# Double-buffered layer norm, constant loads moved to a later stage, and merged mask-table loads in a transformer layer

## The diff under test

There are four parts. The loads of seven constant vectors, 144 of 160 small DMAs of the start, move behind the barrier that ends attention (s_g1 stays). The barrier between the bias table and the norm goes. The norm has two buffers of each kind, and is written as load, statistics, rows and apply, with the load and the statistics of the next block put ahead of the apply of this one. The key tiles are in falling order, so that the masks of a head load with three DMAs in place of eight, and the wait for them moves from TensorE to VectorE's multiply.

```diff
@@ key tiles
-    J = sorted(Jset)
+    J = sorted(Jset, reverse=True)
@@ constants, and the same loads on qC2 ahead of the output projection
-        DA(qC, lambda s, c=c: s.dma_start(s_g2[:, c:c + 1], g2v.ap()[c * 128:(c + 1) * 128].unsqueeze(1)))
-        DA(qC, lambda s, c=c: s.dma_start(s_s3[:, c:c + 1], s3v.ap()[c * 128:(c + 1) * 128].unsqueeze(1)))
-    for c in range(32):
-        DA(qC, lambda s, c=c: s.dma_start(s_s1[:, c:c + 1], s1v.ap()[c * 128:(c + 1) * 128].unsqueeze(1)))
...
+    qC2 = DS("qC2")
+    for c in range(8):
+        DA(qC2, lambda s, c=c: s.dma_start(s_g2[:, c:c + 1], g2v.ap()[c * 128:(c + 1) * 128].unsqueeze(1)))
...
+    qc2_q = qC2.n
@@ bias table
-    barrier()
+    g_read_done = (gme_ms, gtab_q)
     stg.close()
@@ norm
-    for blk in range(NB):
-        prev_v = vC.n
-        DA(qX0, lambda s, cslice=cslice: s.dma_start(x323[:, :, :], xTv[:, :, cslice]),
-           waits=[(vC, prev_v)])
-        DW(wXB, lambda g, cslice=cslice: g.dma_start(xb3[:, :, :], xTv[:, :, cslice]),
-           waits=[(vC, prev_v)])
...
+    def p0_load(blk):
+        p = blk & 1
+        gw = [(sC, g_read_done[0]), (qG, g_read_done[1])] if blk == 0 else []
+        DA(qX0[p], lambda s, cslice=cslice, p=p: s.dma_start(
+            s_x32[p][:, :].rearrange("p (c t) -> p c t", c=8), xTv[:, :, cslice]),
+           waits=[(vC, p0["apl_v"][p])] + gw)
+        DW(wXB[p], lambda g, cslice=cslice, p=p: g.dma_start(
+            s_xb[p][:, :].rearrange("p (c t) -> p c t", c=8), xTv[:, :, cslice]),
+           waits=[(vC, p0["sq_v"][p]), (tM, p0["stat_tm"][p])] + gw)
...
+    p0_load(0)
+    p0_stats(0)
+    for blk in range(NB):
+        if blk + 1 < NB:
+            p0_load(blk + 1)
+        p0_rows(blk)
+        if blk + 1 < NB:
+            p0_stats(blk + 1)
+        p0_apply(blk)
@@ masks
-        for jj in range(NJ):
-            def mdma(s, h=h, jj=jj):
-                off = 127 - 128 * J[jj]
-                src = bass.AP(d_grep, h * 128 * GL + off, [[GL - 1, 128], [1, 128]])
-                return s.dma_start(MT4[:, h, jj, :], src)
-            DA(qMT, mdma, waits=[(qG, grep_q)])
+        for (i0, stp, cnt_) in _offset_runs(_offs_mt):
+            def mdma(s, h=h, i0=i0, stp=stp, cnt_=cnt_):
+                src = bass.AP(d_grep, h * 128 * GL + _offs_mt[i0],
+                              [[GL - 1, 128], [stp, cnt_], [1, 128]])
+                return s.dma_start(MT4[:, h, i0:i0 + cnt_, :], src)
+            DA(qMT, mdma, waits=[(qG, grep_q)] if h == 0 else ())
@@ attention
-        fw = [...] + ([(qMT, mt_q), (qQT[bi], st_p2["qld"][bi])] if h == 0 else [])
+        fw = [...] + ([(qQT[bi], st_p2["qld"][bi])] if h == 0 else [])
...
-              waits=[(sC, e_ms)] + ([(tM, st_p2["av_done_t"][par])] if hx == 0 else []))
+              waits=[(sC, e_ms), (qMT, mt_q)] +
+                    ([(tM, st_p2["av_done_t"][par])] if hx == 0 else []))
```

More of the change, by code:

```diff
@@ L96, in build_nc @@
         Jset.add((127 - o) // 128)
-    J = sorted(Jset)
+    J = sorted(Jset, reverse=True)
     NJ = len(J)
-    assert J[0] >= -HT and NJ % 4 == 0
+    assert min(J) >= -HT and NJ % 4 == 0
     GL = ((OMAX + 256 + 511) // 512) * 512
@@ L224, in build_nc @@
         DA(qC, lambda s, c=c: s.dma_start(s_g1[:, c:c + 1], g1v.ap()[c * 128:(c + 1) * 128].unsqueeze(1)))
-        DA(qC, lambda s, c=c: s.dma_start(s_g2[:, c:c + 1], g2v.ap()[c * 128:(c + 1) * 128].unsqueeze(1)))
-        DA(qC, lambda s, c=c: s.dma_start(s_s3[:, c:c + 1], s3v.ap()[c * 128:(c + 1) * 128].unsqueeze(1)))
-    for c in range(32):
-        DA(qC, lambda s, c=c: s.dma_start(s_s1[:, c:c + 1], s1v.ap()[c * 128:(c + 1) * 128].unsqueeze(1)))
-        DA(qC, lambda s, c=c: s.dma_start(s_s2[:, c:c + 1], s2v.ap()[c * 128:(c + 1) * 128].unsqueeze(1)))
-        DA(qC, lambda s, c=c: s.dma_start(s_sh1[:, c:c + 1], sh1v.ap()[c * 128:(c + 1) * 128].unsqueeze(1)))
-        DA(qC, lambda s, c=c: s.dma_start(s_sh2[:, c:c + 1], sh2v.ap()[c * 128:(c + 1) * 128].unsqueeze(1)))
     DA(qC, lambda s: s.dma_start(s_cv[:, :], c_cv.ap()))
@@ L237, in build_nc @@
       waits=[(qC, consts_q)])
+    st0 = ExitStack()
+    s_xa = sb("s_xa", [128, 8 * TOT], BF16, st0, side="right")
+    xa3 = s_xa[:, :].rearrange("p (c t) -> p c t", c=8)
     qG = DS("qG")
@@ L263, in build_nc @@
     grep_q = qG.n
-    barrier()
+    g_read_done = (gme_ms, gtab_q)
     stg.close()
-    st0 = ExitStack()
-    s_xa = sb("s_xa", [128, 8 * TOT], BF16, st0, side="right")
-    xa3 = s_xa[:, :].rearrange("p (c t) -> p c t", c=8)
     st0b = ExitStack()
[L271 to L279, removed]
+    s_x32 = [sb("s_x320", [128, 8 * 512], F32, st0b, side="right"),
+             sb("s_x321", [128, 8 * 512], F32, st0b, side="right")]
+    s_xb = [sb("s_xb0", [128, 8 * 512], BF16, st0b, side="right"),
+            sb("s_xb1", [128, 8 * 512], BF16, st0b, side="right")]
+    s_xnb = [sb("s_xnb0", [128, 8 * 512], BF16, st0b, side="right"),
+             sb("s_xnb1", [128, 8 * 512], BF16, st0b, side="right")]
+    p_s1 = [ps("p_s1a", [1, 512], F32, st0b), ps("p_s1b", [1, 512], F32, st0b)]
+    p_s2 = [ps("p_s2a", [1, 512], F32, st0b), ps("p_s2b", [1, 512], F32, st0b)]
     p_b1 = ps("p_b1", [128, 512], F32, st0b)
@@ L288, in row @@
         return s_row[:, i * 512:(i + 1) * 512]
[L290 to L294, removed]
-    for blk in range(NB):
-        cslice = slice(blk * 512, (blk + 1) * 512)
-        prev_v = vC.n
-        DA(qX0, lambda s, cslice=cslice: s.dma_start(x323[:, :, :], xTv[:, :, cslice]),
-           waits=[(vC, prev_v)])
-        xq = qX0.n
-        DW(wXB, lambda g, cslice=cslice: g.dma_start(xb3[:, :, :], xTv[:, :, cslice]),
-           waits=[(vC, prev_v)])
-        wq = wXB.n
-        V(lambda v: v.tensor_mul(s_xnb[:, :], s_xb[:, :], s_xb[:, :]),
-          waits=[(wXB, wq), (qXN, prev_xn_store)])
+    qX0 = [DS("qX00"), DS("qX01")]
@@ new lines, in build_nc @@
+    wXB = [DS("wXB0"), DS("wXB1")]
+    qXN = [DS("qXN0"), DS("qXN1")]
+    p0 = {
+        "apl_v": [0, 0], "sq_v": [0, 0], "stat_tm": [0, 0], "statevac_v": [0, 0],
+        "xq": [0, 0], "wq": [0, 0], "xnst": [0, 0], "bc_ms": 0, "stat_ms": [0, 0],
+    }
+    def p0_load(blk):
+        p = blk & 1
+        cslice = slice(blk * 512, (blk + 1) * 512)
+        gw = [(sC, g_read_done[0]), (qG, g_read_done[1])] if blk == 0 else []
+        DA(qX0[p], lambda s, cslice=cslice, p=p: s.dma_start(
+            s_x32[p][:, :].rearrange("p (c t) -> p c t", c=8), xTv[:, :, cslice]),
+           waits=[(vC, p0["apl_v"][p])] + gw)
+        p0["xq"][p] = qX0[p].n
+        DW(wXB[p], lambda g, cslice=cslice, p=p: g.dma_start(
+            s_xb[p][:, :].rearrange("p (c t) -> p c t", c=8), xTv[:, :, cslice]),
+           waits=[(vC, p0["sq_v"][p]), (tM, p0["stat_tm"][p])] + gw)
+        p0["wq"][p] = wXB[p].n
@@ L306, in build_nc, with p0_stats @@
+    def p0_stats(blk):
+        p = blk & 1
+        xb3 = s_xb[p][:, :].rearrange("p (c t) -> p c t", c=8)
+        sq3 = s_xnb[p][:, :].rearrange("p (c t) -> p c t", c=8)
+        V(lambda v, p=p: v.tensor_mul(s_xnb[p][:, :], s_xb[p][:, :], s_xb[p][:, :]),
+          waits=[(wXB[p], p0["wq"][p]), (qXN[p], p0["xnst"][p])])
         sq_ms = vC.n
+        p0["sq_v"][p] = sq_ms
         for c in range(8):
-            T(lambda t, c=c: t.matmul(p_s1[:, :], s_onescb[:, :], xb3[:, c, :],
-                                      start=(c == 0), stop=(c == 7)),
-              waits=[(wXB, wq), (vC, stat_evac_v)] if c == 0 else ())
+            T(lambda t, c=c, p=p, xb3=xb3: t.matmul(p_s1[p][:, :], s_onescb[:, :], xb3[:, c, :],
+                                                    start=(c == 0), stop=(c == 7)),
+              waits=[(wXB[p], p0["wq"][p]), (vC, p0["statevac_v"][p])] if c == 0 else ())
@@ L311, in build_nc @@
         for c in range(8):
-            T(lambda t, c=c: t.matmul(p_s2[:, :], s_onescb[:, :], sq3[:, c, :],
-                                      start=(c == 0), stop=(c == 7)),
+            T(lambda t, c=c, p=p, sq3=sq3: t.matmul(p_s2[p][:, :], s_onescb[:, :], sq3[:, c, :],
+                                                    start=(c == 0), stop=(c == 7)),
               incs=[(tM, 1)] if c == 7 else (),
               waits=[(vC, sq_ms)] if c == 0 else ())
-        stat_ms = tM.n
-        V(lambda v: v.tensor_copy(row(0), p_s1[:, :]), waits=[(tM, stat_ms)])
@@ L318, in build_nc, with p0_rows @@
-        V(lambda v: v.tensor_copy(row(1), p_s2[:, :]))
-        stat_evac_v = vC.n
+        p0["stat_ms"][p] = tM.n
+        p0["stat_tm"][p] = tM.n
+    def p0_rows(blk):
+        p = blk & 1
+        V(lambda v, p=p: v.tensor_copy(row(0), p_s1[p][:, :]),
+          waits=[(tM, p0["stat_ms"][p]), (tM, p0["bc_ms"])])
+        V(lambda v, p=p: v.tensor_copy(row(1), p_s2[p][:, :]))
+        p0["statevac_v"][p] = vC.n
         V(lambda v: v.tensor_scalar_mul(row(0), row(0), 1.0 / D))
@@ L342, in build_nc, with p0_apply @@
           incs=[(tM, 1)])
-        bc_ms = tM.n
-        for c in range(8):
[L345 to L348, removed]
```

(50 more changed lines are left out.)

## The program it belongs to

```python
xn = _layernorm(x, axis=-1)
x = x + attn(xn) + ffn(xn)
# attn: rmsnorm, q/k/v (D=1024, H=16), attention over 44 fixed offsets back in time
#   (0..32, 48, 64, 96, 128, 192, ..., 1024, 1536) with a bias for each offset and head,
#   times a sigmoid gate, @ w_out, + residual; rmsnorm; silu(x@wg)*(x@wu) @ wd; + residual
# ffn: h = silu(x@w1*s1) * (x@w2*s2)        # 1024 -> 4096
#      h = gelu(h@h1*sh1); h = gelu(h@h2*sh2)   # 4096 -> 4096, twice
#      return h@w3*s3                       # 4096 -> 1024
```

## Baseline

| what | value |
|---|---|
| time, median of 2 runs | 5161.78 us (5160.76 to 5162.81) |
| the profiled execution's own time | 5149.26 us |
| its span | 5147.7 us |
| TensorE matmul busy | 4110.2 us (80%) |
| VectorE busy | 1069.6 us (21%) |
| ScalarE busy | 617.0 us (12%) |
| the chain that ended last, by engine | PE 76%, DMA 11%, DVE 6%, SyncE's queue 2% |
| granted clock, mean of the core | 0.844 |

### Profiler output for the unedited kernel

The page is one execution under the profiler, slowest core; times in us unless marked ns, Lnnn a source line. Parts: engine busy times, 40 slices in busy tenths (PEclk is TensorE's granted clock), DMA queues, the critical chain, the costliest instruction groups (busy, mean ns, idle before and its releaser), DMA issues.

```text
span 5147.7 us, 53936 instructions; the slowest of 8 cores (5116.6 to 5147.7 us)
## 1 busy us (share of the span) xinstructions
PE 4110.2 (80%) x20226; PEld 1877.9 (36%) x20226; DVE 1069.6 (21%) x2261; ACT 617.0 (12%) x802; POOL 194.0 (4%) x159
## 2 busy tenths in 40 slices
PE   0111376749999964877989899999998989999999
PEld 0000132324444521433434344444443434444444
DVE  0344322436666643012002000000010200000001
ACT  0000001024444400200011000000002000000000
POOL 0000000000000000000001000000000100000000
PEclk9755688855555566989999999999999999999999
DMA  3422223120000033021356665565685576666667
GB/s 41 88 65 66 49 43 72 17 40 21 15 21 21 16 92 83 20 45 35 100 102 77 83 82 73 75 82 70 79 143 90 70 90 71 77 79 71 79 80 141
DMA packets 496352, 343.12 MB, mean 67 GB/s; under 512 B 67123, under 2 KB 458292, under 8 KB 494052
## 3 DMA queue, kind: packets, MB, share of 16 engines
q0 software_dynamic: 384176, 219.69, 33.6%
q1 hardware_dynamic: 111924, 119.98, 8.4%
HBM read 513.56 MB, written 53.61 MB: 110 GB/s over the span
## 4 chain that ended last, share of the span: by engine, by line
PE 76%; DMA 11%; DVE 6%; SPq 2%; issue 2%; ACT 2%; DVEq 0%; ACTq 0%; POOLq 0%
PE p L950 47%; PE p_B L603 4%; PE p_B L612 4%; PE p_gm L398 3%; PE p_f L884 3%; PE p_f L853 3%; PE p_f L834 3%; DMA s_xb<-xT 2%; PE p_av L651 2%; PE p_gm L460 2%; PE p_o L764 1%; DMA d_grep<-d_gtab 1%; DMA s_hs<-h1T 1%; DMA s_w<-wqkv 1%; SPq L503 1%
## 5 line engine op out<-in xcount | busy, mean ns | idle before, releaser
L950 PE MATMUL p<-s_hb,s_hs 128*128 128x512 bf16 x6144 | 1334.4, 380 | 45.4 <-DMA s_hs<-w1T 17.8
L950 PE MATMUL p<-s_ha,s_hs 128*128 128x512 bf16 x5120 | 1108.5, 380 | 41.6 <-DMA s_hs<-h1T 38.9
L950 PEld LDWEIGHTS p<-s_hb,s_hs 128*128 128x128 bf16 x6144 | 600.6, 98 | 779.2 <-issue 65.5
L950 PEld LDWEIGHTS p<-s_ha,s_hs 128*128 128x128 bf16 x5120 | 501.3, 98 | 648.8 <-issue 47.3
L1008 DVE SCALAR_TENSOR_TENSOR s_oo<-p,s_s,s_rr 128x1024 f32<-128x1024 f32 x16 | 20.5, 1284 | 1997.8 <-PE p L950 1905.8
L623 ACT ACTIVATE s_E<-p_B 128x512 bf16<-128x512 f32 x512 | 305.7, 597 | 419.2 <-PE p_B L612 239.0
L308 PE MATMUL p_s<-s_xb,s_onescb 128*1 128x512 bf16 x56 | 24.9, 624 | 401.1 <-DMA s_xb<-xT 401.1
L612 PEld LDWEIGHTS p_B<-s_qt,s_K 64*128 64x128 bf16 x2048 | 196.0, 137 | 214.1 <-issue 214.1
L603 PE MATMUL p_B<-s_nb,s_onesb 1*128 1x512 bf16 x512 | 263.3, 615 | 9.2 <-DMA s_nb<-d_nb 7.7
L612 PE MATMUL p_B<-s_qt,s_K 64*128 64x128 bf16 x2048 | 263.6, 307 | 0.0
L630 DVE TENSOR_TENSOR s_at<-s_E,s_MT 128x512 bf16<-128x512 bf16 x512 | 217.9, 426 | 168.9 <-ACT s_E L623 125.9
(11 more groups left out here) (98 smaller groups left out, 1886.2 us busy)
## 6 DMA issues: line engine op xcount, KB each, us to landing
s_hs<-h1T POOLq DMA_DIRECT2D x32, 2048.0 KB, 20.8
s_hs<-h2T POOLq DMA_DIRECT2D x32, 2048.0 KB, 19.4
s_hs<-w1T POOLq DMA_DIRECT2D x32, 512.0 KB, 5.8
s_hs<-w2T POOLq DMA_DIRECT2D x32, 512.0 KB, 5.8
s_hs<-w3T POOLq DMA_DIRECT2D x8, 2048.0 KB, 21.6
s_x<-xT SPq DMA_DIRECT2D x7, 2048.0 KB, 15.8
d_grep<-d_gtab SPq DMA_DIRECT2D x16, 512.0 KB, 28.4
d_r<-s_r SPq DMA_DIRECT2D x4, 2048.0 KB, 7.2
```

What stands on the lines that cost most here:

```text
L950: T(lambda t, o2=o2, kc=kc, b=b, pp=pp, src3=src3, sl3=sl3, n_kc=n_kc: t.matmul(pp[:, b * 512:(b + 1) * 512], sl3[:, kc, o2 * 128:(o2 + 1) ...
```

## Timing with the edit

Run time went down by 3.4%.

The changed kernel takes 4996.11 us (median of 12 runs), and against the kernel before the ratio is 0.966, 95% interval 0.965 to 0.968: 3.4% faster, some 175 us of 5161.78.

A forecast was written before the change was run, and what follows sets the result against it. Where TensorE has nothing to do (start, norm, both boundaries of attention), SyncE's issues, loads and VectorE were taken to set the time. Terms: -68 + 67 - 156 - 10 - 35 = -202 us, so 4960 us, range 4915 to 5010.

The forecast's parts named there:

- attention itself: Attention between its two stage boundaries: the forecast sum has no term for it, so its time was taken as unchanged.
- The norm: Layer norm over seven blocks: two buffers bring the period from 64.6 to 38 us, saving 26 us in six blocks, 156 us.
- The first block: Norm's first block: its f32 load queues behind 55 us of table copies; dropping that barrier brings only about 10 us.
- The constants: 144 constant loads: start 68 us shorter, 67 us charged ahead of the gated-tile load after attention; these nearly cancel.
- The masks: Attention's start: 128 table loads become 48, their data (26 us) sets the pace; query load goes out about 35 us earlier.
- The strongest way to no gain: Norm's software load of x crawls, period near 60 us, merged table loads no faster: some 30 us left, 5130 us; not expected.

## Afterwards

### Why the prediction was right in part, and where it failed

The main cause of the gain of 3.4% is the double-buffered norm: with one buffer and the old order put back in the norm and all else changed, the kernel took 0.995 of the time before (0.993 to 0.997) instead of 0.966. The rest is the mask loads, less what attention lost; the merged mask loads were not tried alone, and their share is read from the traces. The forecast was 202 us faster, 4960 us; the timed ratio says 175 us and the traces 154. The step that failed is attention itself, which the sum left unchanged and which grew by 19 us.

- *The norm, six periods shorter by 26 us, 156 us.* The mechanism held: the chain goes from apply through rows to the next apply, with no load in it. The new period was forecast as 38 us and measured as 38.2. The old one was mis-sized: 64.6 us was one block's, the mean was 62.6, so the term is 146 us. Of the 24.4 us per block the load is 18.2 and the statistics are 6.2, by the kernel that kept the loads ahead and put the statistics behind the apply (period 44.3 us).
- *The first block, 10 us from the missing barrier.* The number came out, 9.4 us, but by luck, as the sum of two effects that the forecast did not have: from the write of the bias table to the first VectorE instruction of the apply it took 99.2 us before (93.7 to 192.9) and takes 89.8 us now (22.9 to 112.7). With one buffer and the barrier out it took 73.8 us (22.5 to 96.3). So the missing barrier brings 25 us, and the loads that run ahead take 16 of them back. The loads of the second block, and GpSimd's of the third, issued at 75.3 us, share the DMA engines with the f32 load of the first. That load was issued at 54.9 us and awaited until 112.7 us in the changed kernel, and issued at 53.8 and awaited until 96.3 us with one buffer, while the DMA engines moved 159 GB/s (24 to 115 us) and 156 GB/s (24 to 98 us). The Trainium skill, "DMA: Bandwidth & Descriptors", section "Queues, rings and completion order", says that each DMA engine takes turns between the queues that have work for it. By that rule later loads in GpSimd's queue take turns with the first block's f32 load in SyncE's; the longer load at the same rate agrees with it, though no row shows the turns themselves.
- *The constants, -68 us at the start and +67 after attention.* Measured -70.8 and +75.5 us. The claim that the two nearly cancel held: with the constants back at the start the ratio was 0.966 as well. The later place costs more by the issue, 0.52 us (75.5 us over 144) against 0.47: the median issue of s_s stays at 0.43 us, but single ones took up to 2.0. About 1 us hides behind the load of s_wo, as forecast: from the issue of the gated-tile load to the first matmul of the output projection it took 20.3 us before and takes 19.2 us now.
- *The masks, 35 us.* 38.5 us. The forecast had their data set the pace, 26 us of it, and that did not come: the 48 issues take 24 us, and the query load goes out 0.5 us behind the last of them. In the changed order five of a head's eight tiles are one run of 1280 bytes in DRAM for each partition, so there are also fewer packets: 486884 against 496352 in the whole kernel.
- *Attention itself, taken as unchanged.* This is the step that failed. The diff moved the wait for the masks from TensorE, where it stood once in each query tile, to VectorE, ahead of each of the 512 multiplies, and the sum has no term for it. Attention went from 725.0 to 743.9 us. With the wait ahead of the first multiply alone it took 725.7 us; with nothing but the added waits in the kernel before, 741.3 us; with nothing but the falling key order, 724.9 us. A wait that is met at once makes the gap between two multiplies 0.24 us in place of 0.17.

Against the forecast the traces have 19 us more in attention, 8 us more for the issues behind it, 10 us less saved by the period, and 6 us more saved by the start and the masks: some 31 us, so that -202 becomes -171, near the 175 us of the timed ratio. The two traces give 154 us; the other 17 us lie in the projections (3.6 us longer) and in what follows attention (13.9 us longer in one pair of cores, 0.4 in another, where the norm saved 13.6 us less), and no experiment bears on them. The strongest way to no gain, a software load that crawls while VectorE is busy, did not come: a load has 38 us, and no apply waits for one after the first block.

### What to carry to other kernels

When a wait moves from one engine to another, count how often it is now executed and on which engine's queue: a wait that is long met still has a price. It need not be the busiest engine that pays: VectorE was busy for 61% of attention and TensorE for 93%, and half of the added time still came through. Moving small DMAs from the start to a later stage moves their issue time with them; it pays only where the issuing queue has nothing else to send, so look at what the same queue does next. When loads are let run ahead, the first block pays for it, as the later blocks' loads share the DMA engines with data that is needed at once. And when a stage's period is taken from one block, take the mean of all: the 2 us between 64.6 and 62.6 are 12 us over six blocks.

### What the runs showed of the hardware

- A wait instruction that is met at once costs VectorE 0.07 us: the gap between two multiplies is 0.17 us without it and 0.24 us with it, and behind another operation 0.24 and 0.31 us. The semaphore instruction itself is recorded with 21 ns. The Trainium skill, "VectorE: DVE Perf Modes", section "The DRAIN you can't avoid", says of eight copies that signalling a semaphore after each costs nothing extra. No run here varied the signals; what was varied is the wait ahead of an operation, and that isn't free.
- The same kind of small DMA issue took SyncE 0.47 us at the start and 0.52 us on average behind attention, with single ones up to 2.0 us against 0.43. Why was not tried.
- The mean granted clock of a core also moves with how long each stage takes. It was 0.833 to 0.837 with one buffer in the norm, 0.852 with the constants at the start, and 0.844 in the changed kernel, while the stages themselves kept theirs: 1.00 at the start, where TensorE does nothing, 0.58 to 0.63 in the norm, 0.50 in attention and in the wait behind it, 0.98 over the last 2.7 ms. With the constants at the start 70 us more are spent at 1.00 and 75 us less at 0.50; with one buffer the norm is 131 us longer at 0.58. An estimate from these rows gives means of 0.851 and 0.835, so the stages' lengths account for the difference.
